# Two residual linear layers on one core: idle work of TensorE on a zeroed tile, and another order of the first twenty chunks

## Chip, cores and metric

One of the eight cores of a Trainium2 chip runs the kernel. The metric is the device time of one execution in microseconds, as the median of the runs given.

## The reference, cut

```python
# x (8, 256, 1024), coeff (8,), ids (8,) in 3..7, mask (8, 1024, 1024) of 0/1, W (1024, 1024), b (1024,), weight (8, 1024, 1024)
sign = (2 * mask - 1)
x = x + (einsum('bsi,oi->bso', x, W) + b + einsum('bsi,bio->bso', x, sign) * coeff[:, None, None])
x = x + einsum('bsi,boi->bso', x, weight[ids])
```

All is float32. For each of 8 batches there are two products of 256x1024 by 1024x1024. The first one's matrix is M = I + W^T + coeff * sign, so that the residual is part of it; the second one's is I + weight[id]^T.

## The kernel before, in words

Accuracy comes from splitting each operand in a rounded high part (`x_hi`, `M_hi`, `h_hi`, `w_hi`, type fp32r) and the low rest (`x_lo` and so on). A product of two operands is three matmuls: high by high, high by low, low by high.

The first layer is worked in 64 **chunks** (b, k): batch b, 128 rows k of M. For a chunk n, SyncE loads 512 KB of mask (`load_mask`), ScalarE makes signs of it (`sign`), VectorE adds coeff * sign to W^T (`add_sum`), ScalarE rounds to `M_hi` (`round_M`), VectorE takes the rest (`rest_M`), and TensorE accumulates: 8 units by 3 matmuls of 128x128 by 128x256 (`first`, or `high` with 16 and `low` with 8 of these apart). After 8 chunks ScalarE and VectorE take h out of PSUM, adding the bias (`round_h`, `rest_h`).

The second layer has weight **units** g = 0 to 63: SyncE loads one with four DMAs (`load_unit`), GpSimd adds the identity's diagonal (`add_diagonal`), VectorE transposes it in blocks of 32 (`turn_w`), ScalarE rounds (`round_w`), and VectorE or, for some units (`EARLY_POOLED` and every fourth later on), GpSimd takes the rest (`rest_w`). `second(b, t)` is 24 matmuls of 128x512.

W and the first x are transposed on TensorE by matmuls with the identity (`turn_W(k)`, `turn_x(b, half)`, 8 transposes each), and copied out of PSUM by ScalarE (`copy_WT`, `round_x`).

Batches 0 and 1 are interleaved in the opening: `OPENING` lists their 16 chunks as (0,0), (0,1), (1,0), (0,2), (1,1), ... (0,7), (1,6), (1,7). A chunk of batch 1 has half of its units in `high` (8 matmuls) and `low` (4) and the other half in `rest(k)` (12), since its other PSUM banks are in use at first. Chunks 16 to 19 follow, and from chunk 20 on (`LOOP`) a regular loop on every engine: two chunks and one `second` in turn.

Up to chunk 19 the order of every engine's work is written out by hand, one call a line, and so is SyncE's order of loads. Every engine runs its queue strictly in that order; semaphores tie the queues together. Masks have a ring of 6 places in the opening and of 4 later, units a ring of 4 (`natural`), the first two units lie in `x_nat`. A load waits until its place is free: `load_mask(n)` for `M_done`, `load_unit(g)` for the rest of unit g - 4.

At the start TensorE has nothing to multiply until W and x have landed. `keep_busy(count)` fills this time with transposes of the identity: 15 as soon as GpSimd has built `ident`, and four times 4 among the first real steps. `coeffs` (the eight coefficients spread to all partitions) come by a small DMA, a VectorE copy, a TensorE transpose into `first_ps` bank 3 and another copy.

Of the kernel before, what the change touches and what calls it, by code (L numbers as in the profile page):

```python
# [34 lines left out]
def build(nc, x, coeff, ids, mask, W, bias, weight, out):  # L35
# [18 lines left out]
    with ExitStack() as ctx:  # L54
# [34 lines left out]

        coeff_column, coeff_rows = out_sb[:B, 0, :1], out_sb[:B, 1, :P]  # L90
# [12 lines left out]
        bias_turned = sem("bias_turned")  # L103
        ident_steps = sem("ident_steps")
# [134 lines left out]
        def _(sp):  # L239
# [66 lines left out]
            load_mask(4)  # L306
            load_W(4)
            load_mask(5)
# [18 lines left out]
            load_unit(2)  # L327
            load_mask(OPEN)
            load_unit(3)
            load_unit(4)  # L330
            load_unit(5)
            load_mask(OPEN + 1)
            load_unit(6)
            load_unit(7)
            load_x(2, 0)
            load_mask(OPEN + 2)
            load_unit(8)
            load_unit(9)
            load_mask(OPEN + 3)
# [6 lines left out]
            load_unit(13)  # L346
            load_mask(OPEN + 4)
            load_x_blocks(3, 0, 2)
            load_x_blocks(3, 0, 3)
            load_unit(14)  # L350
            load_mask(OPEN + 5)
            load_unit(15)
            load_unit(16)
            load_mask(OPEN + 6)
# [21 lines left out]
        def _(pool):  # L376
# [103 lines left out]
        def _(pe):  # L480
            def keep_busy(count):

                for _ in range(count):
                    nc.tensor.transpose(first_ps[:, 0, :P], ident[:, :], ident[:, :])
# [167 lines left out]
            low(8)  # L652
            turn_W(7)
            low(9)
            high(10)
            rest(0)
            rest(1)
            high(11)
            rest(2)
            low(10)  # L660
            low(11)
            high(12)
            low(12)
            high(13)
            low(13)
            rest(3)
            rest(4)
            high(14)
            rest(5)
            rest(6)  # L670
            high(15)
            low(14)
            low(15)
            rest(7)
# [26 lines left out]
        def _(act):  # L701
# [87 lines left out]
            copy_WT(2)  # L789
            sign(3)  # L790
            round_x(1, 0)
# [3 lines left out]
            copy_WT(3)  # L795
            round_M(4)
            sign(5)
# [67 lines left out]
            store(0, 2)  # L865
            round_M(20)
            store(0, 3)
            sign(OPEN + 5)
            round_w(14)
            take_out(1, 0)  # L870

# [229 lines left out]
```

## Time and profile before

| what | value |
|---|---|
| median of 3 runs | 390.85 us (389.33 to 394.54) |
| the profiled execution | 389.8 us |
| its span | 388.0 us |
| TensorE busy, matmul row | 380.8 us, 98% |
| VectorE / ScalarE / GpSimd busy | 343.0 / 257.3 / 85.9 us |
| moved by DMA | 88.59 MB, 228 GB/s in the mean |
| granted TensorE clock | 1.00 |

The span reaches from the first to the last instruction of the profile; 1.8 us of the execution's time lie around it. Times in all rows count from the span's start. Engines: PE is TensorE (matmuls), PEld its weight loads, DVE VectorE, ACT ScalarE, POOL GpSimd, SP SyncE; a "q" behind a name is that engine's issuing of DMAs.

### The profile page before, as it was taken

To read this page: it belongs to the slowest core of one execution; us is meant where nothing else is said; L and a number is where in the kernel's file an instruction comes from. 1 tells how busy PE (TensorE), PEld (TensorE's weight loads), DVE (VectorE), ACT (ScalarE), POOL (GpSimd) and SP (SyncE) were. 2 spreads that over 40 slices of the span, in tenths; PEclk is the share of its full clock that TensorE was granted. 3 is DMA by queue.
4 is the path that set the end of the run, shared out by engine and by line. 5 is a ranking of instruction groups with operands and counts; after the bars stand their busy time and mean duration, and the time that the engine had idled before them with its cause. 6 is when DMAs were issued, how large, how long until landed. Compare 5 with 4: busy or idle time off the path is not lost.

```text
span 388.0 us, 7293 instructions
## 1 busy us (share of the span) xinstructions
PE 380.8 (98%) x2448; PEld 348.1 (90%) x2448; DVE 343.0 (88%) x341; ACT 257.3 (66%) x321; POOL 85.9 (22%) x95
## 2 busy tenths in 40 slices
PE   7999999999999999999999999999999999999996
PEld 7999999888899999999999999999999999999885
DVE  0799799977999999899999999999999999998930
ACT  3899957774656765577676877668665785755521
POOL 1102116741041330204003021312004020231000
PEclk9999999999999999999999999999999999999999
DMA  8999686688799999889898979889998889645411
GB/s 263 355 368 363 197 246 198 204 260 189 211 265 275 252 246 235 202 220 242 255 221 248 242 218 249 239 231 240 272 229 239 227 234 277 173 137 172 129 54 54
DMA packets 104281, 88.59 MB, mean 228 GB/s; under 512 B 49459, under 2 KB 90419, under 8 KB 104243
## 3 DMA queue, kind: packets, MB, share of 16 engines
q1 hardware_dynamic: 99472, 79.20, 76.4%
q10 hardware_dynamic: 4770, 8.92, 6.2%
q8 instruction: 19, 0.31, 0.4%
q14 instruction: 20, 0.16, 0.2%
HBM read 79.70 MB, written 8.39 MB: 227 GB/s over the span
## 4 chain that ended last, share of the span: by engine, by line
PE 76%; ACT 7%; DVE 5%; SPq 3%; DMA 3%; issue 2%; POOL 2%; ACTq 0%; POOLq 0%; DVEq 0%
PE second_ps L611 39%; PE first_ps L527 35%; DVE masks L917 2%; SPq L276 2%; DMA x_nat<-in_x_dram 2%; ACT masks L709 1%; ACT M_hi L724 1%; DMA out_sb<-in_condB_coeff_dram 1%; DVE M_lo L925 1%; SPq L273 1%; POOL w_lo_left L184 1%; ACT h_hi L763 1%; ACT WT L704 1%; DMA bias_rows<-in_L_cond_b_dram 1%; DVE w_lo_right L925 1%
## 5 line engine op out<-in xcount | busy, mean ns | idle before, releaser
L527 PE MATMUL first_ps<-x_hi,M_hi 128*128 128x256 f32 x416 | 109.4, 284 | 0.3 <-ACT M_hi L724 0.3
L527 PE MATMUL first_ps<-x_lo,M_hi 128*128 128x256 f32 x416 | 109.0, 283 | 0.0
L527 PE MATMUL first_ps<-x_hi,M_lo 128*128 128x256 f32 x416 | 108.5, 284 | 0.0
L724 ACT CAST M_hi<-masks 128x1024 fp32r<-128x1024 f32 (+1 forms) x57 | 57.6, 1010 | 65.8 <-DVE masks L917 57.7
L917 DVE SCALAR_TENSOR_TENSOR masks<-masks,coeffs,WT 128x1024 f32<-128x1024 f32 x60 | 76.8, 1282 | 9.9 <-ACT masks L709 5.6
L386 POOL TENSOR_TENSOR natural<-natural,ident 32x128 f32<-32x128 f32 x62 | 39.0, 629 | 198.7 <-DMA natural<-in_L_cond_weight_dram 108.7
L933 DVE STREAM_TRANSPOSE natural<-natural 128x1024 f32<-128x1024 f32 x62 | 76.3, 1234 | 6.0 <-POOL natural L386 6.0
L527 PEld LDWEIGHTS first_ps<-x_hi,M_hi 128*128 128x128 f32 x416 | 76.1, 192 | 1.6 <-ACT M_hi L724 0.5
L527 PEld LDWEIGHTS first_ps<-x_lo,M_hi 128*128 128x128 f32 x416 | 76.0, 192 | 0.9
L527 PEld LDWEIGHTS first_ps<-x_hi,M_lo 128*128 128x128 f32 x416 | 75.7, 192 | 0.0
L925 DVE TENSOR_TENSOR M_lo<-masks,M_hi 128x1024 fp32r<-128x1024 f32 (+1 forms) x57 | 68.4, 1199 | 0.6 <-ACT M_hi L724 0.6
L709 ACT ACTIVATE masks<-masks 128x1024 f32<-128x1024 int32 x60 | 63.0, 1055 | 6.8 <-DMA masks<-in_mask_Bx4096x_ik_dram 6.7
L611 PE MATMUL second_ps<-w_hi_left,h_lo 128*128 128x512 f32 x112 | 43.9, 392 | 0.8 <-issue 0.8
L611 PE MATMUL second_ps<-w_hi_right,h_lo 128*128 128x512 f32 x112 | 43.8, 391 | 0.0
L611 PE MATMUL second_ps<-w_hi_right,h_hi 128*128 128x512 f32 x112 | 43.8, 391 | 0.0
L611 PE MATMUL second_ps<-w_hi_left,h_hi 128*128 128x512 f32 x112 | 43.8, 391 | 0.0
L611 PE MATMUL second_ps<-w_lo_left,h_hi 128*128 128x512 f32 x112 | 43.7, 390 | 0.0
L611 PE MATMUL second_ps<-w_lo_right,h_hi 128*128 128x512 f32 x112 | 43.6, 390 | 0.0
L739 ACT CAST w_hi_left<-natural 128x1024 fp32r<-128x1024 f32 x30 | 31.6, 1052 | 15.5 <-DVE natural L933 13.8
L739 ACT CAST w_hi_right<-natural 128x1024 fp32r<-128x1024 f32 x32 | 33.6, 1052 | 7.4 <-DVE natural L933 5.2
L184 DVE TENSOR_TENSOR w_lo_right<-natural,w_hi_right 128x1024 fp32r<-128x1024 f32 x24 | 30.7, 1281 | 0.7 <-ACT w_hi_right L739 0.7
L184 DVE TENSOR_TENSOR w_lo_left<-natural,w_hi_left 128x1024 fp32r<-128x1024 f32 x23 | 28.2, 1231 | 0.2 <-ACT w_hi_left L739 0.2
(101 smaller groups left out, 540.1 us busy)
## 6 DMA issues: line engine op xcount, KB each, us to landing
natural<-in_L_cond_weight_dram SPq DMA_DIRECT2D x248, 128.0 KB, 3.6
masks<-in_mask_Bx4096x_ik_dram SPq DMA_DIRECT2D x59, 512.0 KB, 5.6
out_dram<-out_sb ACTq DMA_DIRECT2D x32, 256.0 KB, 4.0
x_nat<-in_x_dram SPq DMA_DIRECT2D x160, 32.0 KB, 3.4
W_nat<-in_L_cond_W_dram SPq DMA_DIRECT2D x8, 512.0 KB, 8.9
x_nat<-in_x_dram SPq DMA_DIRECT2D x4, 512.0 KB, 6.3
natural<-in_mask_Bx4096x_ik_dram SPq DMA_DIRECT2D x4, 512.0 KB, 9.2
natural<-in_x_dram SPq DMA_DIRECT2D x2, 512.0 KB, 9.4
```

What stands on the lines that cost most here:

```text
L184: return engine.tensor_tensor(w_part(w_lo, g), turned_unit(g), w_part(w_hi, g).bitcast(F32), ALU.subtract)
L273: who = sp.value_load(ids_row[0:1, g // K:g // K + 1], min_val=0, max_val=weight.shape[0] - 1)
L276: sp.dma_start(tile[a * SQ:(a + 1) * SQ, :].rearrange("r (c f) -> r c f", f=Q), weight[bass.ds(who, 1), m * P:(m + 1) * P, a * Q:(a + 1) * ...
L386: nc.gpsimd.tensor_tensor(diag, diag, ones, ALU.add).then_inc(w_diag_added, 1)
L527: return nc.tensor.matmul(acc(b, u), left, right, start=(k == 0 and u % 2 == 0 and j == begins), stop=(k == K - 1 and u % 2 == 1 and j == ...
L611: done = nc.tensor.matmul(out_ps(b, t), left, right, start=(u == 0 and j == 0), stop=(u == K - 1 and j == 2))
L709: nc.scalar.activation(tile.bitcast(F32), tile, ACT.Copy, scale=2.0, bias=-1.0).then_inc(sign_done, 1)
L724: done = nc.scalar.copy(part.rearrange("p u (a j) -> p a u j", j=SQ), whole[:, :, u0:u0 + part.shape[1], :])
L739: nc.scalar.copy(w_part(w_hi, g), turned_unit(g)).then_inc(w_hi_done, 1)
L917: nc.vector.scalar_tensor_tensor(out=tile, in0=tile, scalar=coeffs[:, b:b + 1], in1=WT[:, k, :], op0=ALU.mult, op1=ALU.add).then_inc(sum_d ...
L925: done = nc.vector.tensor_tensor(part.rearrange("p u (a j) -> p a u j", j=SQ), whole[:, :, u0:u0 + part.shape[1], :], rounded.rearrange("p ...
L933: nc.vector.transpose(tile, tile).then_inc(w_turned, 1)
```

## The change

Three things are done together.

1. A view `blank` (128 x 256, one block of `h_lo` that isn't used until `rest_h`) is zeroed by VectorE as its first instruction, with a semaphore `blank_done` of its own. TensorE's first work is then `warm_up(22)`: 22 matmuls of `blank` by `blank`, 128x128 by 128x256, into `first_ps` bank 0, which wait for `blank_done` alone.
2. Of the 31 transposes of `keep_busy` two remain, between `turn_x(0, 0)` and `turn_W(1)`. The transpose of the coefficients goes behind `turn_W(0)`.
3. The written order of steps is another one up to chunk 19, on SyncE, GpSimd, TensorE, ScalarE and VectorE. No step is added or dropped. The loop from chunk 20 on isn't touched.

```diff
+        blank = h_lo[:, 0, K - 1, :]
...
+            def warm_up(count):
+
+                for _ in range(count):
+                    nc.tensor.matmul(first_ps[:, 0, :S], blank[:, :P], blank, start=True, stop=True)
...
+            pe.wait_ge(blank_done, 1)
+            warm_up(22)
             pe.wait_ge(ident_steps, 2)
-            keep_busy(15)
+            turn_W(0)
             pe.wait_ge(coeffs_spread, 1)
             nc.tensor.transpose(first_ps[:, 3, :B], coeff_rows, ident[:B, :B]).then_inc(coeffs_turned, 1)
-            keep_busy(4)
-            turn_W(0)
-            keep_busy(4)
             turn_x(0, 0)
-            keep_busy(4)
+            keep_busy(2)
             turn_W(1)
-            keep_busy(4)
             high(0)
...
+            nc.vector.memset(blank.bitcast(F32), 0.0).then_inc(blank_done, 1)
             dve.wait_ge(coeffs_loaded, DMA)
```

SyncE's loads, from mask 4 on:

```diff
             load_mask(4)
+            load_mask(5)
             load_W(4)
-            load_mask(5)
             load_mask(6)
...
             load_mask(9)
+            load_W(6)
             load_mask(10)
-            load_W(6)
             load_mask(11)
+            load_bias()
+            load_mask(12)
             load_W(7)
-            load_mask(12)
+            load_unit(0)
+            load_unit(1)
             load_mask(13)
             load_mask(14)
-            load_unit(0)
-            load_bias()
-            load_unit(1)
             load_mask(15)
...
+            load_mask(OPEN + 4)
+            load_x_blocks(3, 0, 0)
+            load_unit(12)
             load_x(2, 1)
-            load_unit(12)
-            load_x_blocks(3, 0, 0)
```

The orders of the engines, where the prediction speaks of them (TensorE twice, then GpSimd, ScalarE, VectorE):

```diff
             high(2)
+            low(2)
             high(3)
             turn_W(4)
+            low(3)
             high(4)
-            low(2)
-            low(3)
...
             high(16)
+            low(16)
+            high(17)
+            low(17)
+            high(18)
             turn_x(2, 1)
-            high(17)
-            low(16)
-            low(17)
-            second(1, 0)
-            high(18)
             high(19)
             low(18)
+            second(1, 0)
             low(19)
...
+            add_diagonal(10)
+            pool.wait_ge(w_diag_added, 11)
             rest_w(8)
             pool.wait_ge(w_pooled, 5)
-            add_diagonal(10)
-            pool.wait_ge(w_diag_added, 11)
             add_diagonal(11)
...
             round_M(11)
+            round_M(12)
             sign(13)
             sign(14)
-            round_M(12)
+            round_w(0)
             round_M(13)
-            round_w(0)
+            round_w(1)
+            sign(15)
             round_M(14)
-            sign(15)
-            round_w(1)
-            round_h(0, 0, 3)
+            round_h(0, 0, 2)
             sign(OPEN)
-            round_h(0, 3, 4)
+            round_h(0, 2, 4)
+            round_w(2)
+            round_h(0, 4, 5)
             round_M(15)
-            round_w(2)
-            round_h(0, 4, 7)
+            round_h(0, 5, 8)
             round_w(3)
-            round_h(0, 7, 8)
...
             add_sum(12)
-            turn_bias()
-            rest_M(10)
             rest_M(11)
+            turn_w(0)
+            turn_w(1)
             add_sum(13)
-            turn_w(0)
             rest_M(12)
-            turn_w(1)
             add_sum(14)
             rest_M(13)
             rest_w(0)
+            turn_bias()
```

## Rows read from the trace of the kernel before

**Rows 1.** The page, busy time of TensorE's matmul and weight-load rows.
```profile
PE 380.8 (98%) x2448; PEld 348.1 (90%) x2448; DVE 343.0 (88%) x341; ACT 257.3 (66%) x321; POOL 85.9 (22%) x95
```

**Rows 2.** Busy time by stretch (stretch, length; per engine us and count; clock; DMA; GB/s).
```profile
30.00:40.00 10.00, 10.00 (x87) 9.98 (x86) 10.00 (x11) 9.72 (x13) 2.61 (x3) 1.00 1.08 365
...
80.00:100.00 20.00, 18.81 (x111) 16.48 (x110) 14.81 (x13) 11.04 (x13) 4.67 (x6) 1.00 0.86 227
...
160.00:200.00 40.00, 40.00 (x267) 36.94 (x266) 39.35 (x40) 27.24 (x34) 8.14 (x10) 1.00 0.89 245
```

**Rows 3.** TensorE in order of time (start, us, work, [idle before]): its later waits.
```profile
57.05 1.22 PE L527 MATMUL first_ps<-x_hi,h_lo 128*128 128x256 f32 x8 [0.38 <-DVE h_lo L925]
...
93.64 1.09 PE L522 MATMUL turn_ps<-ident,x_nat 128*128 128x128 f32 x8 [0.43 <-DMA x_nat<-in_x_dram]
...
99.33 0.47 PE L611 MATMUL second_ps<-w_hi_left,h_lo 128*128 128x512 f32 x1 [0.75 <-issue]
```

**Rows 4.** TensorE in order of time, 0 to 25 us.
```profile
1.59 3.46 PE L484 MATMUL first_ps<-ident 128*128 128x128 f32 x15 [1.59 <-POOL ident L395]
5.48 0.27 PE L618 MATMUL first_ps<-ident,out_sb 8*128 8x8 f32 x1 [0.43 <-DVE out_sb L962]
...
6.59 1.92 PE L501 MATMUL turn_ps<-ident,W_nat 128*128 128x128 f32 x8
...
9.15 1.66 PE L522 MATMUL second_ps<-ident,x_nat 128*128 128x128 f32 x8
...
12.85 1.22 PE L527 MATMUL first_ps<-x_hi,M_hi 128*128 128x256 f32 x8 [0.30 <-ACT M_hi L724]
...
24.55 1.03 PE L501 MATMUL turn_ps<-ident,W_nat 128*128 128x128 f32 x8
```

**Rows 5.** TensorE's weight loads of transposes, before and after 10.4 us.
```profile
8.94 1.63 PEld L522 LDWEIGHTS second_ps<-ident,x_nat 128*128 128x128 f32 x8
...
10.97 0.90 PEld L501 LDWEIGHTS turn_ps<-ident,W_nat 128*128 128x128 f32 x8
```

**Rows 6.** GpSimd waiting for W(0), W(1), W(4); SyncE's issue of x(0,0), its landing.
```profile
6.27 0.45 POOL L401 TENSOR_TENSOR W_nat<-W_nat,ident 128x128 f32<-128x128 f32 x1 [4.74 <-DMA W_nat<-in_L_cond_W_dram]
9.54 0.46 POOL L401 TENSOR_TENSOR W_nat<-W_nat,ident 128x128 f32<-128x128 f32 x1 [2.81 <-DMA W_nat<-in_L_cond_W_dram]
...
22.82 0.46 POOL L401 TENSOR_TENSOR W_nat<-W_nat,ident 128x128 f32<-128x128 f32 x1 [3.99 <-DMA W_nat<-in_L_cond_W_dram]
...
1.26 0.58 SPq L258 DMA_DIRECT2D x_nat<-in_x_dram  x1
...
x_nat<-in_x_dram SPq DMA_DIRECT2D x1, 512.0 KB, 6.4
```

**Rows 7.** ScalarE and VectorE in order of time, ahead of the first product.
```profile
8.54 1.01 ACT L704 COPY WT<-turn_ps 128x1024 f32<-128x1024 f32 x1 [2.95 <-PE turn_ps L501]
10.84 1.02 ACT L749 CAST x_hi<-second_ps 128x1024 fp32r<-128x1024 f32 x1 [1.29 <-PE second_ps L522]
11.75 1.05 ACT L724 CAST M_hi<-masks 128x1024 fp32r<-128x1024 f32 x1
...
9.70 1.38 DVE L917 SCALAR_TENSOR_TENSOR masks<-masks,coeffs,WT 128x1024 f32<-128x1024 f32 x1 [3.74 <-ACT WT L704]
```

**Rows 8.** VectorE, ScalarE, GpSimd in order of time: bias, units 10, 11, 3.
```profile
47.23 0.21 DVE L959 STREAM_TRANSPOSE bias_col<-bias_rows 128x32 f32<-128x32 f32 x1 [1.84 <-DMA bias_rows<-in_L_cond_b_dram]
...
96.88 2.35 DVE L184 TENSOR_TENSOR w_lo_left<-natural,w_hi_left 128x1024 fp32r<-128x1024 f32 x2
...
64.02 1.07 ACT L739 CAST w_hi_left<-natural 128x1024 fp32r<-128x1024 f32 x1
...
65.23 2.93 POOL L184 TENSOR_TENSOR w_lo_left<-natural,w_hi_left 128x1024 fp32r<-128x1024 f32 x1 [1.88 <-ACT w_hi_left L739]
```

**Rows 9.** SyncE's issuing in order of time: weight unit 1.
```profile
45.97 2.45 SPq L276 DMA_DIRECT2D x_nat<-in_L_cond_weight_dram x4
```

More of the change, by code:

```diff
@@ L103, in build @@
         bias_turned = sem("bias_turned")
+        blank_done = sem("blank_done")
         ident_steps = sem("ident_steps")
@@ L652, in _ @@
             low(8)
+            low(9)
             turn_W(7)
-            low(9)
             high(10)
+            low(10)
             rest(0)
+            high(11)
             rest(1)
-            high(11)
+            high(12)
             rest(2)
-            low(10)
             low(11)
-            high(12)
+            high(13)
             low(12)
-            high(13)
             low(13)
+            high(14)
             rest(3)
             rest(4)
-            high(14)
             rest(5)
+            low(14)
+            high(15)
             rest(6)
-            high(15)
-            low(14)
+            rest(7)
             low(15)
-            rest(7)
             second(0, 0)
@@ L789, in _ @@
             copy_WT(2)
+            round_x(1, 0)
             sign(3)
-            round_x(1, 0)
             round_M(2)
@@ L795, in _ @@
             copy_WT(3)
+            sign(5)
             round_M(4)
-            sign(5)
             copy_WT(4)
@@ L836, in _ @@
             round_h(1, 4, 5)
+            sign(OPEN + 1)
             round_w(5)
             round_h(1, 5, 6)
-            sign(OPEN + 1)
             round_w(6)
-            round_h(1, 6, 7)
             take_out(0, 0)
-            round_h(1, 7, 8)
+            round_h(1, 6, 8)
+            sign(OPEN + 2)
+            round_w(7)
+            round_M(OPEN)
+            round_x(2, 0)
+            take_out(0, 1)
             store(0, 0)
-            round_w(7)
-            sign(OPEN + 2)
-            take_out(0, 1)
-            round_M(OPEN)
             round_w(8)
-            round_x(2, 0)
             store(0, 1)
+            round_w(9)
+            take_out(0, 2)
             sign(OPEN + 3)
             round_M(17)
-            round_w(9)
-            take_out(0, 2)
             take_out(0, 3)
             round_w(10)
+            round_M(18)
             round_w(11)
-            round_M(18)
+            sign(OPEN + 4)
+            round_M(19)
+            sign(OPEN + 5)
             round_x(2, 1)
-            round_M(19)
             round_w(12)
-            sign(OPEN + 4)
-            round_w(13)
             store(0, 2)
             round_M(20)
+            round_w(13)
             store(0, 3)
-            sign(OPEN + 5)
+            take_out(1, 0)
             round_w(14)
-            take_out(1, 0)
             for n in range(LOOP, CHUNKS):
@@ L971, in _ @@
             rest_M(1)
+            rest_x(1, 0)
             add_sum(3)
-            rest_x(1, 0)
             rest_M(2)
+            rest_M(3)
             add_sum(4)
-            rest_M(3)
+            add_sum(5)
             rest_M(4)
-            add_sum(5)
             add_sum(6)
@@ L988, in _ @@
             rest_M(8)
+            rest_M(9)
             add_sum(10)
-            rest_M(9)
             add_sum(11)
+            rest_M(10)
             add_sum(12)
-            turn_bias()
-            rest_M(10)
             rest_M(11)
+            turn_w(0)
+            turn_w(1)
             add_sum(13)
-            turn_w(0)
             rest_M(12)
-            turn_w(1)
             add_sum(14)
@@ L1002, in _ @@
             rest_w(0)
+            turn_bias()
+            turn_w(2)
+            turn_w(3)
+            rest_h(0, 0, 2)
+            add_sum(15)
             rest_M(14)
-            add_sum(15)
-            turn_w(2)
-            rest_h(0, 0, 2)
-            turn_w(3)
             rest_w(2)
@@ L1010, in _ @@
             rest_h(0, 2, 8)
-            add_sum(OPEN)
-            turn_w(4)
-            turn_w(5)
-            rest_h(1, 0, 3)
-            turn_w(6)
-            rest_h(1, 3, 5)
-            rest_w(5)
-            turn_w(7)
-            rest_h(1, 5, 8)
-            rest_w(7)
+            turn_w(4)
+            rest_h(1, 0, 1)
+            turn_w(5)
+            rest_h(1, 1, 3)
+            turn_w(6)
+            rest_w(5)
+            rest_h(1, 3, 4)
+            turn_w(7)
+            rest_h(1, 4, 8)
+            rest_w(7)
+            add_sum(OPEN)
+            rest_M(OPEN)
             turn_w(8)
             add_sum(17)
+            rest_x(2, 0)
             turn_w(9)
-            rest_x(2, 0)
-            turn_w(10)
-            rest_M(OPEN)
             add_sum(18)
             rest_w(9)
+            turn_w(10)
             turn_w(11)
             rest_M(17)
+            add_sum(19)
             rest_w(10)
             rest_w(11)
-            add_sum(19)
             turn_w(12)
@@ L1036, in _ @@
             turn_w(13)
+            add_sum(20)
             rest_M(19)
-            add_sum(20)
+            rest_x(2, 1)
+            turn_w(14)
             rest_w(12)
-            rest_x(2, 1)
+            rest_M(20)
             rest_w(13)
-            turn_w(14)
-            rest_M(20)
             for n in range(LOOP, CHUNKS):
```

17 lines of the change are left out of this document (8 added, 9 removed).

## The prediction, made before the changed kernel ran

> **What bounds the kernel now.** I read first the busy times of the page. TensorE's matmul row is busy 380.8 of 388.0 us [rows 1], so at most 7.2 us of the span are TensorE idle. The change leaves all 2304 products (64 chunks of 24, 32 output tiles of 24) as they are, so it can gain only from that idle time and from useless work of TensorE.
>
> Second, the busy time of each engine by stretch [rows 2]. In 160 to 200 us TensorE is busy 40.00 of 40.00 and VectorE 39.35: TensorE is the bound of the loop, and VectorE has 0.65 us in 40 to spare. The loop's code isn't touched. In 30 to 40 us TensorE, VectorE (10.00) and ScalarE (9.72) are all full, and the queues move 365 GB/s: the opening is tight on four resources at once. In 80 to 100 us VectorE has 14.81 of 20 and ScalarE 11.04: room. What the change can do is decided before 105 us.
>
> Third, what TensorE waits for [rows 3] and its own order in time at the start [rows 4]. After the first product at 12.85 us it waits three times: 0.38 us for `M_lo` from VectorE at 56.7, 0.43 for x(2,1) at 93.2, and 0.75 ahead of `second(1, 0)` at 98.6. The last is called "issue", but VectorE's two `rest_w` (10 and 11) run 96.88 to 99.23, and the matmul starts at 99.33 [rows 8], so I read it as a wait for them. These are 1.56 us. All else is the start: 12.85 us go by before a product. So I write the time as (start of the first product) + (the fixed TensorE work behind it) + (waits).
>
> **The start, step by step.** Before 12.85 us TensorE runs 31 idle transposes, two of W and one of x. Which of them is late because of data? W(0) has landed at 6.27 (GpSimd's wait for it ends) [rows 6]; `turn_W(0)` begins at 6.59 and takes 1.7 us for 8 transposes, at half speed: the weight loads take 1.63 us for 8 at 8.94 and 0.90 for 8 at 10.97 [rows 5]. The clock column reads 1.00 all along, but these rows show TensorE going from its lower level (1.2 GHz) to its upper (2.4) at about 10.4 us, behind 4.9 us of unbroken work since 5.48, and behind a pause of 0.43 us at 5.05 for the coefficients [rows 4]. x(0,0) lands at 1.26 + 6.4 = 7.66 [rows 6] and is turned from 9.15: 1.5 us late, for no reason but TensorE's queue. From there: round x 10.84, round M(0) 11.75, product 12.85 [rows 4, 5, 7].
>
> With the change, the first idle work needs only a VectorE memset of 128x256, which depends on nothing. No row has it; the bounds are 0.1 us and one 128x1024 pass of 1.2; I take 0.3 since it is a quarter of such a pass, so it ends near 1.1. Then 22 products of 128x256. Warm ones have a pitch of 0.12 us (0.96 for 8); cold ones I put at 0.12 x 1.63 / 0.90 = 0.22 (the ratio of the two rows of weight loads), so 22 take 2.6 to 4.8 us and end between 3.7 and 5.9, without a pause and ahead of W(0). VectorE's memset stands ahead of its wait for the coefficients, which ends at 5.2: no cost. I take the clock to be up by 6.2 us. Then: `turn_W(0)` 6.3 to 7.2 (0.90 as at 10.97); the coefficient transpose behind it, harmless since `add_sum(0)` is due later; copy of W^T 7.3 to 8.3 (1.01, [rows 7]); `add_sum(0)` 8.4 to 9.8 (1.38); `turn_x(0, 0)` from 7.7 to 8.6; round x 8.8 to 9.8; round M(0) 9.9 to 10.8; first product 10.9. That is **2.0 us** earlier than 12.85. The two remaining idle transposes (0.2 us) lie in the wait for W(1), which lands at 9.54 [rows 6], and `turn_W(1)` is over by 10.4. With the clock still low the same steps give `turn_W(0)` to 8.0, x from 8.1 to 9.7, product 11.8: 1.0 us earlier. So 1.0 to 2.0, and 2.0 is taken.
>
> **What the DMA lets through.** From about 2 us on the queues are saturated; a load of 512 KB takes 0.524 MB / 365 GB/s = 1.44 us [rows 2]. W(4) lands at 22.8 now. It is moved behind mask 5, so it lands at 24.2. `turn_W(4)` begins at 24.55 now [rows 4]; `low(2)` (4 products, 0.48 us) goes ahead of it, so it would come at 25.0 unshifted. It can therefore be only 0.8 us early, against 2.0. I lower this to a loss of 0.9 (not 1.2), as the two transfers overlap and only the first transposes wait. The end values are 0 and 1.2. **2.0 - 0.9 = 1.1 us.** TensorE has no idle time after that in which the rest could be won back.
>
> **30 to 60 us.** The wait at 56.7 has its root in VectorE: it idles 1.84 us at 45.4 for the bias [rows 8], and its queue is in order. The change issues the bias before mask 12 and turns it four steps of VectorE later: the wait goes, and with it TensorE's 0.38. The bias's four issues come ahead of mask 12, about 1.4 us of SyncE's queue; mask 12 isn't urgent. `round_M(12)` ahead of `sign(13)` and `sign(14)` suits this. Gain 0.4, bounds 0 and 0.4. **1.5.**
>
> **The first `second`.** `second(0, 0)` waits for weight unit 3, whose low part is GpSimd's. Now ScalarE rounds it 64.02 to 65.1, GpSimd subtracts 65.23 to 68.16 (2.93 us) [rows 8], and TensorE's own work before is over at about 68.2: no room at all. With the change TensorE arrives 1.5 us earlier, at 66.8. By adding up ScalarE's new order (0.95 us for each full pass, 0.37 for a 128x256 one) I get `round_w(3)` at 63.0 and GpSimd ready at 67.0: a new wait of 0.2. A 1.5 us stall is the upper bound, none the lower. **1.3.**
>
> **80 to 105 us.** `turn_x(2, 1)` goes behind `high(17)`, `low(16)`, `low(17)` and `high(18)`, and `second(1, 0)` behind `high(19)` and `low(18)`; TensorE comes to the latter about 3 us later than it does now with units 10 and 11 due no later, so the 0.75 goes. x(2,1) is now loaded behind mask 20, one block of x(3) and unit 12; TensorE needs it near 97 instead of 93.2, and unit 12's place is freed earlier by about 1.5 us, so the 0.43 goes too. `low(16)` and `low(17)` come earlier and need `rest_M(17)` near 94.4; now it runs 95.8 to 97.0. VectorE's 5 us of idle time in this stretch [rows 2] and its new order (`turn_w(10)` and `turn_w(11)` first) put it near 91 in my sum. GpSimd's `add_diagonal(10)` ahead of `rest_w(8)` (2.4 us) helps just this. Gain 1.2; bounds -1 (if `rest_M(17)` stays where it is, TensorE waits) and 1.2. **2.5 us.**
>
> Behind 105 us nothing changes: the loop has no TensorE wait in either. So the span is 388.0 - 2.5 = 385.5, and with the 1.8 us around the span (389.8 for the profiled execution) 387.3 us. The median of the three runs, 390.85, lies 1.05 above that execution; half of this offset is added: **387.8 us**. A measurement of this kernel tells about 2% (7.8 us) from no change; the gain is 0.6%.
>
> **A rule against the change.** What rows show: the weight loads fell from 0.20 to 0.11 us each while nothing but transposes had run [rows 5]. The Trainium skill (TensorE: Matmul & The Clock Gate, Part 4: PE-mode transpose) has it that the full clock "doesn't engage" for transposes, which don't count as busy in the same way. By that rule the changed kernel would warm up on its 22 products and then cool during 5 us of transposes and waits, and its first products would run at the lower level. Whether or not a page says so, that is the fourth rival below, and the trace speaks against it.
>
> **The rivals.**
> 1. *The clock comes up late* (the idle products end at 5.9, a pause follows as at 5.05 now, and the rise is again near 10): the start gains 1.0, nothing is lost at W(4), the rest is as above: 1.0 - 0 + 0.4 - 0.2 + 1.2 = 2.4, less up to 1.3 for slow transposes of W(1) and a slow `high(0)`: 388.6. For it: the pause at 5.05 now went with a late rise. Chance 0.14.
> 2. *The supply eats the gain*: ScalarE and VectorE are full in the opening, and one order or another holds TensorE at `turn_W(4)`, at `second(0, 0)` (up to 1.5 us) and at `low(17)` (up to 1). Then 2.5 - 1.3 - 1.0 - 0.2 = 0: 389.8. Chance 0.18.
> 3. *Slower: SyncE's queue.* Units 0 and 1 now stand ahead of masks 13 and 14. Four issues of one unit take 2.45 us [rows 9], two units 4.9, and the transfers 2.9. Mask 13 is due at ScalarE at about 46.0, and I have it landing at 45. If the masks before it and the units together are over 1 us later than I think, `sign(13)` holds everything behind it in ScalarE's queue, `round_w(3)` included, and the lateness goes straight to `second(0, 0)`. The full 4.9 less the margin of 1 is 3.9: 391.2; with the wait at `second(0, 0)` doubled 392.5. Chance 0.07.
> 4. *The transposes let the clock fall*: product at 11.8, and 24 products of `high(0)`, `low(0)` at 0.22 instead of 0.12 us: 2.4 - 1.0 = 1.4 us later than now, less the 1.4 of waits that go (0.4 - 0.2 + 1.2): 389.8. Chance 0.03.
> 5. *More gain*: no loss at W(4) and at unit 3: 2.5 + 0.9 + 0.2 = 3.6: 386.2 by the profiled execution. Chance 0.10.
>
> **How the numbers follow.** The forecast has 0.48: 386.8 to 388.8. The range is 385.5 (rival 5, less the run's own spread) to 391.0 (rival 2 and the offset of the median); it leaves out rival 3 and the ends of the others. Faster by over 2% would need 382.9, more than all of TensorE's idle time: 0.01. Slower by over 2% needs 398.6, twice rival 3: 0.02. Within: 0.97.
>
> **What would show it.** Right: the first product at about 10.9, `turn_W(0)` at 0.9 us for 8, a wait of about 0.5 at `turn_W(4)`, none at 56, 0.2 at `second(0, 0)`, none in 85 to 105, span 385.5. Wrong: `turn_W(0)` still at 1.7 us (rival 1), TensorE waits over 1 us between 12 and 70 (2), ScalarE waiting for mask 13 or 14 (3), or `high(0)` at 1.9 us for 8 (4).

## The result, and the profile after

The changed kernel takes 387.4 us (median of 18, 386.63 to 389.25), the kernel before in the same series 390.68 (18 runs). The ratio is 0.9923, with a 95% interval of 0.9902 to 0.9943: a gain of 0.8%, clear of the noise but far inside 2%. The forecast was 387.8 (385.5 to 391.0). All ratios leave out executions more than 1.5% slower than the fastest of their kernel; the medians have them. The profiled execution took 387.56 us, its span 385.8 against 388.0.

The page's busy times of the changed kernel, which answer to [rows 1]:

```profile
PE 379.6 (98%) x2441; PEld 346.3 (90%) x2441; DVE 345.6 (90%) x342; ACT 257.4 (67%) x321; POOL 83.3 (22%) x95
```

Its busy time by stretch, with the columns of [rows 2]:

```profile
30.00:40.00 10.00, 10.00 (x87) 9.97 (x87) 10.00 (x12) 9.72 (x13) 1.56 (x2) 1.00 1.11 346
80.00:100.00 20.00, 20.00 (x128) 18.12 (x127) 19.06 (x16) 12.37 (x14) 5.57 (x6) 1.00 0.81 217
160.00:200.00 40.00, 40.00 (x264) 36.79 (x264) 39.25 (x39) 27.74 (x35) 6.47 (x9) 1.00 0.96 243
```

The loop is as it was. In 80 to 100 us TensorE is now full (18.81 before) and VectorE busy 19.06 instead of 14.81. What TensorE waits for over the whole span (us in total, times, longest), and below it its order in time; these answer to [rows 3] and [rows 4]:

```profile
PE first_ps L486 <- DVE h_lo L965: 1.2, 1, 1.2
PE turn_ps L508 <- POOL W_nat L403: 0.7, 2, 0.5
PE turn_ps L508 <- DMA W_nat<-in_L_cond_W_dram: 0.5, 2, 0.3
PE first_ps L534 <- ACT M_hi L729: 0.4, 1, 0.4
```
```profile
1.19 5.07 PE L486 MATMUL first_ps<-h_lo 128*128 128x256 f32 x22 [1.19 <-DVE h_lo L965]
6.25 1.57 PE L508 MATMUL turn_ps<-ident,W_nat 128*128 128x128 f32 x8
...
9.48 0.98 PE L508 MATMUL turn_ps<-ident,W_nat 128*128 128x128 f32 x7 [0.27 <-DMA W_nat<-in_L_cond_W_dram]
10.67 0.33 PE L508 MATMUL turn_ps<-ident,W_nat 128*128 128x128 f32 x1 [0.20 <-POOL W_nat L403]
11.43 1.22 PE L534 MATMUL first_ps<-x_hi,M_hi 128*128 128x256 f32 x8 [0.44 <-ACT M_hi L729]
...
24.13 0.98 PE L508 MATMUL turn_ps<-ident,W_nat 128*128 128x128 f32 x7 [0.23 <-DMA W_nat<-in_L_cond_W_dram]
25.57 0.33 PE L508 MATMUL turn_ps<-ident,W_nat 128*128 128x128 f32 x1 [0.46 <-POOL W_nat L403]
...
67.74 0.47 PE L618 MATMUL first_ps<-w_hi_left,h_lo 128*128 128x512 f32 x1
```

All three late waits are gone; a new one has come at `turn_W(4)`, in two pieces: seven transposes wait 0.23 us for the load, the last one 0.46 for GpSimd's diagonal. That diagonal took 1.30 us, where the one of [rows 6] took 0.46. GpSimd of the changed kernel in order of time, with its rest of unit 3 for [rows 8], and below it VectorE's `add_sum` beside the diagonals of W(1) and W(4):

```profile
9.57 1.04 POOL L403 TENSOR_TENSOR W_nat<-W_nat,ident 128x128 f32<-128x128 f32 x1 [2.85 <-DMA W_nat<-in_L_cond_W_dram]
...
24.22 1.30 POOL L403 TENSOR_TENSOR W_nat<-W_nat,ident 128x128 f32<-128x128 f32 x1 [5.38 <-DMA W_nat<-in_L_cond_W_dram]
...
65.19 2.41 POOL L186 TENSOR_TENSOR w_lo_left<-natural,w_hi_left 128x1024 fp32r<-128x1024 f32 x1 [5.98 <-ACT w_hi_left L744]
```
```profile
9.01 1.28 DVE L921 SCALAR_TENSOR_TENSOR masks<-masks,coeffs,WT 128x1024 f32<-128x1024 f32 x1 [0.84 <-ACT WT L709]
...
23.92 1.28 DVE L921 SCALAR_TENSOR_TENSOR natural<-natural,coeffs,WT 128x1024 f32<-128x1024 f32 x1 [0.40 <-ACT natural L714]
```

W(4)'s diagonal began at 24.22 while that `add_sum` ran, and ended at 25.52, 0.32 us behind it. W(1)'s began at 9.57, took 1.04 and also ended 0.32 us behind an `add_sum`. In the kernel before both took 0.46. The long diagonal is thus GpSimd held by a VectorE instruction; experiments 9 to 11 show the same the other way round.

As the set of TensorE's steps ahead of each of the following places is the same in both kernels, one can follow how early it is against the kernel before: 1.42 us at the first product, 0.44 at `turn_x(0, 1)` (27.64 against 28.08), about 1.0 behind `low(13)`, 0.57 at `second(0, 0)` (67.74 against 68.31), 2.25 at `second(1, 1)` (108.39 against 110.64), the last step ahead of the loop, 2.25 at the last 27 us of products (355.39 against 357.64), 2.2 at the end.

### The profile page after: what moved, and what is told of

Read it like the earlier page. It is cut to its first block, busy times and chain, and to the rows that moved or that the text cites. A ratio compares the mean times of both kernels' runs of the same rounds, so it can differ in the third digit from the quotient of the medians.

```text
span 385.8 us, 7281 instructions
## 1 busy us (share of the span) xinstructions
PE 379.6 (98%) x2441; PEld 346.3 (90%) x2441; DVE 345.6 (90%) x342; ACT 257.4 (67%) x321; POOL 83.3 (22%) x95
## 4 chain that ended last, share of the span: by engine, by line
PE 93%; SPq 3%; DMA 3%; POOL 0%; issue 0%; ACT 0%; POOLq 0%
PE first_ps L534 40%; PE second_ps L618 40%; PE first_ps L618 6%; PE turn_ps L534 3%; DMA W_nat<-in_L_cond_W_dram 3%; PE second_ps L534 3%; SPq L253 2%; PE turn_ps L529 1%; PE turn_ps L508 1%; SPq L260 1%; SPq L243 0%; POOL W_nat L403 0%; ACT out_sb L775 0%; POOLq L401 0%
## 5 line engine op out<-in xcount | busy, mean ns | idle before, releaser
L921 DVE SCALAR_TENSOR_TENSOR masks<-masks,coeffs,WT 128x1024 f32<-128x1024 f32 x60 | 77.9, 1300 | 7.3 <-ACT masks L714 5.7
L388 POOL TENSOR_TENSOR natural<-natural,ident 32x128 f32<-32x128 f32 x62 | 35.5, 573 | 198.2 <-DMA natural<-in_L_cond_weight_dram 99.4
L929 DVE TENSOR_TENSOR M_lo<-masks,M_hi 128x1024 fp32r<-128x1024 f32 (+1 forms) x57 | 69.3, 1216 | 1.9 <-ACT M_hi L729 1.7
```

What stands on the lines that cost most here:

```text
L388: nc.gpsimd.tensor_tensor(diag, diag, ones, ALU.add).then_inc(w_diag_added, 1)
L921: nc.vector.scalar_tensor_tensor(out=tile, in0=tile, scalar=coeffs[:, b:b + 1], in1=WT[:, k, :], op0=ALU.mult, op1=ALU.add).then_inc(sum_d ...
L929: done = nc.vector.tensor_tensor(part.rearrange("p u (a j) -> p a u j", j=SQ), whole[:, :, u0:u0 + part.shape[1], :], rounded.rearrange("p ...
```

## The experiments

All ratios are to the kernel before on the same chip, with a 95% interval. "Span" is that of the one profiled execution. The spans of the 12 executions of experiment 1 lie between 386.9 and 389.3, so a difference of a microsecond between two single spans proves little; a table behind experiment 12 compares the traces place by place.

**1. The new start alone**, in the old order.

```diff
+            pe.wait_ge(blank_done, 1)
+            warm_up(22)
             pe.wait_ge(ident_steps, 2)
-            keep_busy(15)
+            turn_W(0)
...
+            keep_busy(2)
             turn_W(1)
-            keep_busy(4)
             high(0)
...
+            nc.vector.memset(blank.bitcast(F32), 0.0).then_inc(blank_done, 1)
```

> The kernel before with the new start alone (memset, 22 idle products, two idle transposes, coefficients behind turn_W(0)); its own order of everything else. Theory (the gains are a ledger along TensorE): first product at 11.4 us as in the changed kernel, about 0.2 lost at turn_W(3), W(4) in its old place costs nothing, the waits at 56, 93 and 98 stay (1.5 us together): span 386.8, so 1.2 less than 388.0. Rival (the supply of the old order eats it): the span stays at 387.7 to 388.0, with longer waits at 56 or 93.

Measured: 389.11 us, ratio 0.9987 (0.9963 to 1.0011), span 388.4. The first product came at 10.88, two microseconds early, and at `second(1, 1)` 0.30 us of that was left (110.34 against 110.64). The theory fell; the rival's place was right. That the span is 0.4 us longer than before is not the start's doing: 0.66 us went in the loop, whose code is the same, at a wait of 0.32 us for `M_lo` at 164.04 and what followed it. TensorE's wait, in total and in order of time, and then VectorE in order of time show where it went:

```profile
PE first_ps L534 <- DVE h_lo L930: 1.1, 1, 1.1
...
56.54 1.22 PE L534 MATMUL first_ps<-x_hi,h_lo 128*128 128x256 f32 x8 [1.07 <-DVE h_lo L930]
...
164.04 0.39 PE L534 MATMUL first_ps<-x_lo,M_hi 128*128 128x256 f32 x1 [0.32 <-DVE M_lo L930]
```
```profile
42.85 1.28 DVE L922 SCALAR_TENSOR_TENSOR masks<-masks,coeffs,WT 128x1024 f32<-128x1024 f32 x1
46.71 0.21 DVE L964 STREAM_TRANSPOSE bias_col<-bias_rows 128x32 f32<-128x32 f32 x1 [2.58 <-DMA bias_rows<-in_L_cond_b_dram]
```

VectorE reached its turn of the bias at 44.1 instead of 45.4, but the bias came at 46.7 instead of 47.2: its idle time grew from 1.84 to 2.58 us. The 4 KB of bias stand in SyncE's queue behind mask 14 and unit 0, and mask 14 waits for `M_done`. An earlier start mostly makes VectorE wait longer there: it came 1.25 us earlier and the bias 0.5.

**2. The new order alone**, with the old start.

```diff
-            pe.wait_ge(blank_done, 1)
-            warm_up(22)
             pe.wait_ge(ident_steps, 2)
-            turn_W(0)
+            keep_busy(15)
             pe.wait_ge(coeffs_spread, 1)
             nc.tensor.transpose(first_ps[:, 3, :B], coeff_rows, ident[:B, :B]).then_inc(coeffs_turned, 1)
+            keep_busy(4)
+            turn_W(0)
+            keep_busy(4)
             turn_x(0, 0)
-            keep_busy(2)
+            keep_busy(4)
             turn_W(1)
+            keep_busy(4)
...
-            nc.vector.memset(blank.bitcast(F32), 0.0).then_inc(blank_done, 1)
```

> The changed kernel with the old start (31 idle transposes, no memset). Theory: first product at 12.85; turn_W(4) comes late enough that W(4) behind mask 5 costs nothing; the waits at 56, 93 and 98 are gone: span 386.0, so the order alone gives nearly all of the 2.2 us and the two parts don't add up. Rival (the parts add up): 388.0 less (2.2 - 1.4) = 387.2.

Measured: 388.32 us, ratio 0.9949 (0.9921 to 0.9978), span 386.4, 0.4 over the theory and 0.8 under the rival. The first product was at 12.40 and `turn_W(4)` at 24.71 had no wait. `second(0, 0)` began at 67.62, earlier than the changed kernel's 67.74, and `second(1, 1)` at 108.24 (changed: 108.39), with a start a microsecond later. So in these traces the order alone has the whole gain up to the loop, and the new start adds nothing to it. The span is longer than the changed kernel's for one wait in the loop:

```profile
117.30 0.38 PE L534 MATMUL first_ps<-x_lo,M_hi 128*128 128x256 f32 x1 [0.56 <-DVE M_lo L931]
```

With its refill this cost 0.82 us. VectorE came late to that `M_lo`: a weight unit had landed later, and GpSimd's diagonal of it began at 112.14, beside an `add_sum`, and took 1.36 us. In the changed kernel it began at 111.58 and took 0.46, and TensorE had no wait.

**3. W(4) ahead of mask 5 again**, in the changed kernel.

```diff
             load_mask(4)
-            load_mask(5)
             load_W(4)
+            load_mask(5)
```

> The changed kernel with W(4) loaded ahead of mask 5 again. Theory: TensorE's two waits at turn_W(4) (0.2 for the load and 0.5 for GpSimd's diagonal) go, and 0.4 to 1.0 us of it reaches the end: span 384.8 to 385.4. Rival: mask 5 comes 1.4 us later, ScalarE's sign(5) and what is behind it hold TensorE as long, or second(0, 0) waits for GpSimd's rest of unit 3 instead: span 385.8 or more.

Measured: 387.04 us, ratio 0.9926 (0.9902 to 0.995), span 385.8: no change at the end, as the rival had it. The waits moved to the mask's side, as TensorE in order of time shows:

```profile
23.64 1.03 PE L508 MATMUL turn_ps<-ident,W_nat 128*128 128x128 f32 x8
24.44 1.19 PE L534 MATMUL first_ps<-x_hi,M_lo 128*128 128x256 f32 x8
26.18 0.74 PE L534 MATMUL second_ps<-h_hi,M_hi 128*128 128x256 f32 x4 [0.55 <-ACT w_hi_right L729]
```

Of the 0.4 to 1.0 us of the theory, however, 0.60 did reach `second(1, 1)` (107.79 against 108.39). A wait of 0.32 us for `M_lo` at 116.61, in the loop, took 0.58 of it back in this execution.

**4. Idle transposes in the place of the zeroed products.**

```diff
-            pe.wait_ge(blank_done, 1)
-            warm_up(22)
             pe.wait_ge(ident_steps, 2)
+            keep_busy(21)
             turn_W(0)
```

> The changed kernel with 21 transposes of the identity in the place of the 22 idle products, from 1.6 us on without a pause. Theory (unbroken work of any kind raises the clock): the weight loads of transposes get fast at 7 to 8 us as in the changed kernel, first product at 11.3 to 11.8, span 385.7 to 386.2. Rival (transposes don't count as work for the clock; the Trainium skill, TensorE: Matmul & The Clock Gate, Part 4): turn_W(0), turn_x(0, 0) and turn_W(1) all at the low level, first product near 12, and the first products at 0.22 us instead of 0.12: span 387 to 388.

Measured: 387.14 us, ratio 0.9931 (0.9899 to 0.9964), span 385.5. TensorE in order of time:

```profile
1.60 4.30 PE L491 MATMUL first_ps<-ident 128*128 128x128 f32 x21 [1.60 <-POOL ident L397]
6.08 1.09 PE L508 MATMUL turn_ps<-ident,W_nat 128*128 128x128 f32 x8 [0.18 <-DMA W_nat<-in_L_cond_W_dram]
...
10.91 1.22 PE L534 MATMUL first_ps<-x_hi,M_hi 128*128 128x256 f32 x8 [0.27 <-ACT M_hi L728]
```

`turn_W(0)` ran at the upper level with nothing but transposes before it. The zeroed tile and its earlier beginning bring nothing that this run shows. The Trainium skill's rule that the full clock "doesn't engage" for transposes (TensorE: Matmul & The Clock Gate, Part 4: PE-mode transpose) doesn't hold in this run.

**5. The bias alone moved**, in the kernel before. This came out of experiment 1.

```diff
             load_W(7)
+            load_bias()
             load_mask(12)
...
             load_unit(0)
-            load_bias()
...
-            turn_bias()
...
             rest_w(0)
+            turn_bias()
```

> The kernel before with the bias alone moved: loaded ahead of mask 12, turned behind rest_w(0) on VectorE. Theory: VectorE's idle 1.8 us and with it TensorE's wait at 56.7 (0.38, 0.54 with the refill of its pipeline) go; the tail's waits at 93 and 98 stay: span 387.4 to 387.6. Rival: second(0, 0) waits for GpSimd's rest of unit 3 instead, since that was ready at 68.16 and second(0, 0) began at 68.31: span 388.0.

Measured: 387.42 us, ratio 0.9955 (0.9925 to 0.9985), span 385.5. That is 2.5 us less than before in the profile, where the theory had 0.5 and the rival nothing: both fell. By the ratio it is 0.6 to 2.9 us. TensorE and then GpSimd in order of time:

```profile
10.85 1.21 PE L527 MATMUL first_ps<-x_hi,M_hi 128*128 128x256 f32 x8
...
91.22 1.09 PE L522 MATMUL turn_ps<-ident,x_nat 128*128 128x128 f32 x8
...
96.83 0.47 PE L611 MATMUL second_ps<-w_hi_left,h_lo 128*128 128x512 f32 x1 [0.69 <-issue]
```
```profile
63.42 2.54 POOL L184 TENSOR_TENSOR w_lo_left<-natural,w_hi_left 128x1024 fp32r<-128x1024 f32 x1 [2.32 <-ACT w_hi_left L739]
```

Two things are to be seen. The first product came at 10.85 with the old start: the clock rose early in this execution. So the fair comparison is experiment 1, whose first product came at 10.88: there `second(1, 1)` began at 110.34, here at 108.13. I read these 2.2 us as the moved bias letting the early start through. A trace of this kernel with a late first product is missing. And behind it all is early: unit 3's low part is ready at 65.96 instead of 68.16, `second(0, 0)` begins at 66.57, the wait for x(2,1) is gone with no change to its load, and only the one ahead of `second(1, 0)` stays, at 0.69.

**6. The new start and the moved bias.** Edits 1 and 5 together.

> The kernel before with the new start and the moved bias, nothing else. With the new start alone VectorE's wait for the bias grew from 1.84 to 2.58 us and TensorE's at low(13) from 0.38 to 1.07. Theory (the bias is what ate the start's gain): first product 10.9 to 11.4, no wait at 56, second(0, 0) at 66.5 to 67.2 instead of 67.8, span 386.4 to 387.0: more than the two alone added up. Rival (GpSimd's unit 3, then the waits of the tail, hold the end): second(0, 0) at 67.8 or the tail's waits longer by as much, span 387.6 to 388.0.

Measured: 387.6 us, ratio 0.9942 (0.9914 to 0.9969), span 385.5; first product 11.19, no wait at 56, `second(0, 0)` at 66.56. These places are as the theory had them, and the span is 0.9 us under its lower end. That the two give more than their sum isn't shown: at `second(1, 1)` start alone had gained 0.30, bias alone 2.51, both together 2.88. Beside 5, the new start adds nothing that these intervals resolve.

**7. TensorE's tail alone**, in the kernel before.

```diff
             high(16)
-            turn_x(2, 1)
-            high(17)
             low(16)
+            high(17)
             low(17)
-            second(1, 0)
             high(18)
+            turn_x(2, 1)
             high(19)
             low(18)
+            second(1, 0)
             low(19)
```

> The kernel before with TensorE's order alone changed from high(16) to second(1, 1). Theory (TensorE's order needs the other engines' order): the waits at 93 and 98 (1.5 us with the refills) go, but low(17) waits about 1.1 us for rest_M(17), which ends at 97.0, and high(19) about 0.7 for round_M(19): span 387.8 to 388.6, no gain. Rival (coming later to second(1, 0) and turn_x(2, 1) is enough, as the prediction's sentence has it): no waits there, span 386.5 to 386.9.

Measured: 391.5 us, ratio 1.0052 (1.002 to 1.0084), span 389.1, 0.5 over the theory's range. TensorE in order of time:

```profile
96.28 1.22 PE L527 MATMUL first_ps<-x_hi,M_lo 128*128 128x256 f32 x8 [0.71 <-DVE M_lo L925]
97.34 1.12 PE L527 MATMUL first_ps<-x_hi,M_hi 128*128 128x256 f32 x8
98.30 1.12 PE L527 MATMUL first_ps<-x_lo,M_hi 128*128 128x256 f32 x8
99.26 1.04 PE L522 MATMUL turn_ps<-ident,x_nat 128*128 128x128 f32 x8
102.34 1.22 PE L527 MATMUL first_ps<-x_hi,M_hi 128*128 128x256 f32 x8 [2.04 <-ACT M_hi L724]
```

The waits sit where the theory put them, at `low(17)` and `high(19)`; the second is 2.0 instead of 0.7. Coming later to `second(1, 0)` isn't enough. With the other engines' later order as well (9 to 11) TensorE waits nowhere behind `second(0, 0)`.

**8. W(4) first, with the old order of chunks 4 and 5** on ScalarE and VectorE.

```diff
             copy_WT(3)
-            sign(5)
             round_M(4)
+            sign(5)
...
             rest_M(2)
+            add_sum(4)
             rest_M(3)
-            add_sum(4)
+            rest_M(4)
             add_sum(5)
-            rest_M(4)
```

SyncE's part is that of experiment 3.

> The changed kernel with W(4) ahead of mask 5 again and, with it, ScalarE's round_M(4) ahead of sign(5) and VectorE's rest_M(3), rest_M(4) ahead of add_sum(5), as before. With W(4) alone moved, TensorE waited 0.55 for round_M(4) and 0.24 for round_M(5), and the span stayed at 385.8. Theory: the first of these goes, 0.3 to 0.6 us reach the end, span 385.2 to 385.5. Rival (any order pays there, as the masks, W and both engines are full): the wait moves on to turn_x(0, 1) or high(5), span 385.8 or more.

Measured: 388.12 us, ratio 0.996 (0.9937 to 0.9983), span 385.8: the rival. The wait at `high(4)` is gone, 0.2 us were lost at `low(3)` instead, `turn_x(0, 1)` began at 26.88 instead of 27.64, and `second(0, 0)` at 67.83 instead of 67.74. TensorE was 0.8 us earlier at 27 us and had lost it by 68, in part to a wait of 0.34 for ScalarE at 63.15.

**9 to 11. The changed kernel's later order on the old chunks 0 to 15**: with the new start and the moved bias (9), with the moved bias (10), alone (11). SyncE's part of the edit, beside TensorE's of 7 and the later part of the other engines:

```diff
             load_unit(2)
-            load_mask(OPEN)
             load_unit(3)
+            load_mask(OPEN)
             load_unit(4)
-            load_unit(5)
             load_mask(OPEN + 1)
+            load_unit(5)
+            load_mask(OPEN + 2)
             load_unit(6)
```

> The kernel before with the new start, the moved bias and the changed kernel's order from the middle of the opening on (SyncE behind unit 2, GpSimd's diagonal 10, TensorE behind second(0, 3), ScalarE behind round_h(1, 4, 5), VectorE behind rest_h(0, 2, 8)). The order of chunks 0 to 15 is the old one. Theory (two independent gains: the bias up to second(0, 0), the tail's order behind it): second(0, 0) at 66.6 as in start_bias, no TensorE wait behind it, 318.1 us from there to the end as in the changed kernel: span 384.7. Rival (the tail's order doesn't keep up with an earlier TensorE): waits of 0.6 us or more in 85 to 120, span 385.3 to 385.8.

> The same with the old start (31 idle transposes). Theory (the first products can come anywhere from 10.9 to 12.85, since W(3), W(4) and the masks set the pace up to 30 us): second(0, 0) within 0.6 us of start_bias_tail's, span 384.7 to 385.3. Rival (the start counts in full): if the first product is at 12.4 or later, span 1.4 us above start_bias_tail's.

> The kernel before with the changed kernel's order behind the same places, old start, bias where it was. Theory: VectorE still waits for the bias and TensorE about 0.4 to 1.1 at low(13), second(0, 0) at 67.8 to 68.3, the waits at 93 and 98 gone: span 385.9 to 386.4. Rival (the tail's order needs the earlier arrival too): waits there, span 387 or more.

Measured: 391.06, 391.52 and 394.12 us; ratios 1.0009 (0.9974 to 1.0044), 1.0007 (0.9973 to 1.004) and 1.0116 (1.0089 to 1.0143); spans 390.7, 389.7 and 392.9. None of the theories and rivals had the mechanism, though the 392.9 of 11 lies in its rival's "387 or more". One part of the theories held: behind `second(0, 0)` TensorE has no wait in any of the three, so the waits at 93 and 98 are the later order's to remove. The loss lies ahead of it. Of 9, in order of time: TensorE's long wait and what follows it, then GpSimd, then VectorE, and last one VectorE row of experiment 6:

```profile
68.04 1.23 PE L534 MATMUL second_ps<-h_hi,M_lo 128*128 128x256 f32 x4 [3.49 <-DVE w_lo_right L929]
69.07 0.41 PE L534 MATMUL turn_ps<-h_lo,w_hi_right 128*128 128x256 f32 x1
69.28 0.41 PE L534 MATMUL turn_ps<-h_hi,w_hi_right 128*128 128x256 f32 x1
```
```profile
56.27 2.45 POOL L186 TENSOR_TENSOR w_lo_left<-x_nat,w_hi_left 128x1024 fp32r<-128x1024 f32 x1 [0.36 <-ACT w_hi_left L744]
64.88 2.56 POOL L186 TENSOR_TENSOR w_lo_left<-natural,w_hi_left 128x1024 fp32r<-128x1024 f32 x1 [6.16 <-ACT w_hi_left L744]
```
```profile
55.65 0.81 DVE L929 TENSOR_TENSOR M_lo<-masks,M_hi 128x512 fp32r<-128x512 f32 x1
56.38 2.88 DVE L929 TENSOR_TENSOR w_lo_right<-masks,w_hi_right 128x512 fp32r<-128x512 f32 x1
...
64.56 0.67 DVE L929 TENSOR_TENSOR M_lo<-masks,M_hi 128x512 fp32r<-128x512 f32 x1
65.16 2.83 DVE L929 TENSOR_TENSOR w_lo_right<-masks,w_hi_right 128x512 fp32r<-128x512 f32 x1
67.91 2.43 DVE L957 SCALAR_TENSOR_TENSOR h_lo<-first_ps,bias_col,h_hi 128x256 fp32r<-128x256 f32 x6
```
```profile
56.46 0.68 DVE L930 TENSOR_TENSOR w_lo_right<-masks,w_hi_right 128x512 fp32r<-128x512 f32 x1
```

A subtraction of 128x512 on VectorE takes 0.68 us by itself, as in experiment 6. Here it takes 2.88 and 2.83, and both times it ends 0.5 us behind a GpSimd subtraction that was under way. Unit 3 is loaded ahead of mask 16, so GpSimd's rest of unit 1 begins at 56.3 (58.7 in experiments 5 and 6) and falls on VectorE's subtractions of chunk 14. In 5 and 6 the same GpSimd work lies beside transposes and `rest_h`, and nothing is lost: the transposes read one tile, and `rest_h` has one of its two tiles in PSUM (2.44 us for 6). The changed kernel loads unit 3 as early, but its VectorE order has transposes and `rest_h` there, so its GpSimd subtractions at 56.80 and 65.19 hold up nothing. The Trainium skill states this (SBUF — State Buffer, SBUF: two separate sides): a GpSimd instruction that reads SBUF and a VectorE one with two SBUF inputs need the same port pair, and the one that starts first has it for its whole length while the other waits. The rows agree: twice 2.2 us here, 2.89 and 2.83 us in 10, and in 11 an `add_sum` of 3.42 us instead of 1.27 and a subtraction of 2.83. No experiment put unit 3 back behind mask 16, so the cause is shown by the rows and not by a removal.

TensorE's rows show the second price. Behind the wait of 3.49 us its products start every 0.21 us instead of 0.12 until about 74. The stretch, with the columns of [rows 2], has a granted clock of 0.50, the lower level (1.2 GHz):

```profile
68.00:70.00 2.00, 1.96 (x9) 1.96 (x10) 2.00 (x6) 0.00 (x0) 1.02 (x3) 0.50 0.70 205
```

The mean for the execution is 0.991 (0.996 in 10, 0.991 in 11). Four of the twelve executions of 9 had a clock of 1.0, with spans of 384.0, 384.6, 386.1 and 388.3; the first two are the theory's 384.7. They have no trace, so why they are short isn't shown.

**12. No idle work at all**, in the changed kernel.

```diff
-            pe.wait_ge(blank_done, 1)
-            warm_up(22)
...
-            keep_busy(2)
```

> The changed kernel without any idle work of TensorE (no memset, no idle products, no idle transposes). Theory: turn_W(0) begins at 6.2 at the low level, the first product comes at 11.5 to 12.2, the first products take 0.22 us each for 3 to 5 us, which is 1.5 to 2.5 us lost at the front; the supply has hidden 0.8 us of the start's gain in the changed kernel, so 0.7 to 2 us reach the end: span 386.5 to 387.8. Rival 1 (the supply hides all of it): 385.8. Rival 2 (the clock stays low while the loads leave pauses): 390 or more.

Measured: 388.13 us, ratio 0.997 (0.9949 to 0.9991), span 386.0. TensorE in order of time:

```profile
6.26 1.94 PE L508 MATMUL turn_ps<-ident,W_nat 128*128 128x128 f32 x8 [6.26 <-DMA W_nat<-in_L_cond_W_dram]
8.13 0.27 PE L625 MATMUL first_ps<-ident,out_sb 8*128 8x8 f32 x1
8.33 1.97 PE L529 MATMUL second_ps<-ident,x_nat 128*128 128x128 f32 x8
10.09 1.92 PE L508 MATMUL turn_ps<-ident,W_nat 128*128 128x128 f32 x8
12.34 1.22 PE L534 MATMUL first_ps<-x_hi,M_hi 128*128 128x256 f32 x8 [0.34 <-ACT M_hi L726]
```

TensorE waits 6.26 us, and its 24 transposes run at the lower level; but they alone bring the clock up, and the first products are at full speed. The first product is 0.9 us later than in the changed kernel, the span 0.2 longer: nearest to rival 1. By the ratios the idle work is worth more: they differ by 0.5%, and their intervals don't touch, but each is to another series of the kernel before. How much it is stays open between these.

**The traces side by side.** The start of three steps of TensorE, and the span (us). The steps ahead of `second(1, 1)` are the same set in every kernel, and behind it stands the untouched loop.

| kernel | first product | `second(0, 0)` | `second(1, 1)` | span | from `second(1, 1)` to the end |
|---|---|---|---|---|---|
| before | 12.85 | 68.31 | 110.64 | 388.0 | 277.4 |
| changed | 11.43 | 67.74 | 108.39 | 385.8 | 277.4 |
| 1 start | 10.88 | 67.81 | 110.34 | 388.4 | 278.0 |
| 2 order | 12.40 | 67.62 | 108.24 | 386.4 | 278.2 |
| 3 W(4) first | 11.02 | 67.29 | 107.79 | 385.8 | 278.0 |
| 4 idle transposes | 10.91 | 67.48 | 108.09 | 385.5 | 277.4 |
| 5 bias | 10.85 | 66.57 | 108.13 | 385.5 | 277.4 |
| 6 start, bias | 11.19 | 66.56 | 107.76 | 385.5 | 277.8 |
| 7 TensorE's tail | 11.18 | 67.83 | 111.74 | 389.1 | 277.4 |
| 8 W(4) first, old 4 and 5 | 11.01 | 67.83 | 108.46 | 385.8 | 277.4 |
| 9 start, bias, tail | 10.97 | 71.63 | 113.28 | 390.7 | 277.4 |
| 10 bias, tail | 10.87 | 70.48 | 112.32 | 389.7 | 277.4 |
| 11 tail | 13.11 | 74.22 | 115.52 | 392.9 | 277.4 |
| 12 no idle work | 12.34 | 68.05 | 108.65 | 386.0 | 277.4 |

Ten of fourteen loops take 277.4 us. The other four lost 0.4 to 0.8 us, each at a wait or a late product behind VectorE's `M_lo`. Among the kernels of the changed order (2, 3, 4, 8, 12 and the changed one) the first product lies anywhere from 10.91 to 12.40, and `second(1, 1)` between 107.79 and 108.65.

## Why the prediction was right, and where not

The time, the sign and the size were right: 2.5 us forecast for the span, 2.2 in the profiles; 3.05 for the medians (390.85 to 387.8), 3.3 measured, 0.8% by the ratio. The account behind it was right in part only. Its largest term, the start's 2.0, isn't what carries the gain: without the new start the same order is as early at the loop (2), and the new start alone had 0.30 us left there (1). The sum came out in part by luck, as the profile before happened to show one of the late first products (12.85), and with an early one this term would have been near nothing. The steps:

- *The bound.* Right for these two traces: TensorE is full from the first product to the end except for the waits in the rows. "Behind 105 us nothing changes" isn't assured, as four other traces lost 0.4 to 0.8 us in the loop.
- *The start, 2.0.* The term was mis-sized: 1.42, first product at 11.43. The clock wasn't up by 6.2: `turn_W(0)` took 1.57 us instead of 0.9, and W(1)'s diagonal took 1.04 us, beside VectorE's `add_sum`, and held the last transpose. In the five other profiles with the new start it came at 10.88 to 11.19. With the old start it came at 10.85, 10.87 and 11.18 in three profiles and at 12.40, 12.85 and 13.11 in three. So 12.85 is one outcome of the old start, not its value. The reading of [rows 5] was right; that the late rise is a property of the kernel was not.
- *W(4), -0.9.* Right in size, -1.0 measured, half of it from a part that had no term, GpSimd's diagonal at 1.30 us beside an `add_sum`. The cause as put ("it is moved behind mask 5") isn't all: with W(4) first TensorE was 0.6 us earlier at the loop (3), with the old order of chunks 4 and 5 besides it was not (8), and in neither did the span change. Masks, W, ScalarE and VectorE are all near their limit there, which the second view had said.
- *The wait for the bias, +0.4.* +0.5 measured at its place. Its weight was misjudged. It was called a small wait of TensorE; it is the point at which most of a gain ahead of it is lost (1), as its time is set by SyncE's queue. Moved alone it gave a span of 385.5 (5).
- *`second(0, 0)`, -0.2.* -0.4 from `low(13)` on; GpSimd's rest of unit 3 ended at 67.60 and TensorE began at 67.74, so the mechanism was as put. The sum had `round_w(3)` at 63.0 and GpSimd ready at 67.0; they came at 63.97 and 67.60.
- *80 to 105 us, +1.2.* +1.7 with the refills of TensorE's pipeline. "TensorE comes to the latter about 3 us later [...], so the 0.75 goes" is wrong as a reason: that alone made the kernel slower (7). The condition named beside it, `rest_M(17)` in time by VectorE's order, is what carries it: it ran at 92.55 to 93.7. The kernels 9 to 11, with the other engines' later order, have none of these waits.
- *The rivals.* Rival 1 half came: the clock rose late in `turn_W(0)`. Rival 2 names what happened to the start's gain without the bias (1). Rival 3's sign came, not its price: ScalarE waited 0.36 and 0.77 us for masks 13 and 14, and TensorE wasn't held. Rival 4 is excluded by 4 and 12.

What is shown: the start alone has no gain that its ratio resolves (from 0.4% faster to 0.1% slower), the bias alone has 0.45% by its ratio, the order without the start 0.5%, the whole 0.8%. What is not: how the 0.8% divide. The intervals of 2, 5, 6 and of the changed kernel overlap, and the order of the later chunks was never measured without the collision of 9 to 11.

## What to carry to other kernels

When several engines run fixed orders near their limit, a gain at the front is worth what the next event that others time, such as a landing, lets through. Look for small transfers behind large ones in a queue that also waits for semaphores, and issue them early: here it was 4 KB of bias. Compare kernels at several places of the trace, as single spans of one kernel differ by 2 us. Move a piece of such an order only with the pieces of the other engines that it is aligned with, and look at what runs on VectorE beside each GpSimd instruction.

## What the runs showed that wasn't expected

- A VectorE instruction with two SBUF inputs takes 2.8 us instead of 0.68 when a GpSimd subtraction of 2.4 us is under way; one that has one of its two tiles in PSUM isn't held (2.44 us for 6). The other way round, a GpSimd diagonal takes 1.04 and 1.30 us instead of 0.46 when an `add_sum` is under way.
- The same idle transposes (1.6 to 5.05 us, a pause of 0.43, then on) brought the clock up in time for `turn_W(0)` at 6.13 in one execution and only at 10.4 in another: 2 us of difference in the first product with no change in the start (experiment 5 and the kernel before).
- Behind a wait of TensorE of 3.5 us that ended at 68 us the granted clock was 0.50 until 74, and each of the next products started 0.09 us later than at the upper level.
